# Two graph layers on one core: the biased copy of y folded into a double-buffered y, and a layer norm's scale and shift in three GpSimd instructions

## The chip, the core and the metric

The kernel runs on one NeuronCore of a Trainium2 chip. The metric is the device time of one execution in microseconds. Engines are called as in the profile: PE is the tensor engine, PEld its weight loads, DVE the vector engine, ACT the scalar engine, POOL is GpSimd, SP the engine that issues all DMAs of this kernel. Each engine works through its own list of instructions in order and waits on semaphores; SBUF is the on-chip memory, PSUM holds the results of matmuls.

## The reference

128 images of 128 tokens with 512 features pass two graph layers, each with a residual and a layer norm without weights. Float32 throughout.

```python
x = _layernorm(x + _L0_gnn_ref(x, adj, L0_gnn_weight, L0_gnn_wq, L0_gnn_wk), axis=-1)
x = _layernorm(x + _L1_gnn_ref(x, adj, L1_gnn_Wq, L1_gnn_bq, ..., L1_gnn_Wo, L1_gnn_bo), axis=-1)
...
# layer 0
output, q, k = feature @ weight, feature @ wq, feature @ wk
alpha = jnp.maximum(q @ k^T, 0.0) * (graph != 0)
alpha = jax.nn.softmax(alpha, axis=1)
return alpha @ output
...
# layer 1: 16 heads of 32
q, k, v = heads(x @ Wq + bq), heads(x @ Wk + bk), heads(x @ Wv + bv)
scores = where(mask == 0, -inf, q @ k^T / sqrt(32))
return softmax(scores) @ v @ Wo + bo
```

## The kernel before, in words

Matrices are split into a high and a low float16 part, and a product is three matmuls (high by high, high by low, low by high). The images are worked in 32 groups of four (`GB`). The work is a software pipeline written out by hand: one table for each engine (`PE_ORDER`, `ACT_ORDER`, `DVE_ORDER`, `POOL_ORDER`, `SP_ORDER`) lists the steps of one period as (step, number, age), and `schedule` repeats the table, with an age of 1 meaning the group before. A step waits on semaphores for what it needs; no planner moves anything. One period takes about 76 us and works on up to three groups: layer 0 of a new one, layer 1 of the one before, the end of layer 1 of the one before that.

The steps that matter here, for group g and image k of 0 to 3:

- `g` on PE is the last product of layer 0. `g` on DVE adds x and writes `y_sb` (L828), then takes mean and variance (L831, L833) into `ln0`. `g` on POOL, `scale_and_shift`, turns them into a factor and an offset in four instructions of one column (L891, L892, L894, L896). `norm0` on ACT applies them to `y_sb` in place (L660); `y_parts` makes the high part on ACT (L671) and the low part on POOL (L900), both into `y_p`.
- `yT` on SP transposes `y_p[k]` into `yT[k]` by DMA (L405). The first of the four waits until PE has finished `v` number 3 of the group before, since that is the last reader of the old `yT`.
- On PE, `v` number 0 reads `yT[0]`, and the first `q` reads all four.
- `residual1` on POOL (L916) writes `yb` = y + bias, which `fin` on DVE (L869) adds to the last product of layer 1 much later. `yb` has one buffer for each k, so `residual1` waits for `fin` of the group before (`f_free`). In POOL's table, ("residual1", 3, 1) stands between ("g", 0, 0) and ("g", 1, 0), and DVE's `g` of the next group waits for `residual1` of the last (`yb_ready`), because it overwrites `y_sb`.
- `x_parts` and `xT` do the same for the next group's x: `x_p` is transposed into `xT` (L362), and PE's `t` number 0 waits for all four. The softmax's `p_p` is transposed into `pT`, 16 times for each group (L410).

PE's order from the end of one `v` to the first `q` is: `v` 3 of the old group, `PV` 3, `S` 3, `fin` 0, `v` 0, `q` 0.

Tiles stand in SBUF one behind the other in the order of their declarations, each start rounded up to 32 bytes. What this gives, in bytes from the start of a partition, with the rest from a multiple of 256 in brackets: `mhalf` 68288 (192), `mone` 68320 (224), `x_sb` 68352 (0), `adj01` 78592 (0), `x_p` 80640 (0), `y_p` 88832 (0), `xT` 97024 (0), `yT` 105216 (0), `y_sb` 125792 (96), `v_p` 152672 (96), `yb` 160864 (96), `p_p` 193888 (96), `pT` 202080 (96), `z_sb` 216416 (96). All slices of these that a transpose reads or writes are 2048 bytes long and 2048 apart (`adj01` 1024 in all).

Of the kernel before, what the change touches and what calls it, by code (L numbers as in the profile page):

```python
# [137 lines left out]
def graph_layers(nc, x, adj, w0, wq0, wk0, wq, bq, wk, bk, wv, bv, wo, bo, out):  # L138
# [34 lines left out]
    with ExitStack() as ctx:  # L173
        def sb(name, shape, dt=F32):
            return ctx.enter_context(nc.sbuf_tensor(name, shape, dt))
# [12 lines left out]
        bvc = sb("bvc", [P, KT])  # L188
        bo_all = sb("bo_all", [P, D])
        mhalf = sb("mhalf", [P, 1])  # L190
        mone = sb("mone", [P, 1])


        x_sb = sb("x_sb", [P, X_BUFS, GB, D])
# [17 lines left out]


        v_p = sb("v_p", [P, 2, GB, D], F16)
        yb = sb("yb", [P, GB, D])


        sm = sb("sm", [P, SM_BUFS, 4, P])
# [112 lines left out]
        def raw(words):  # L331
            return words.bitcast(F32).rearrange("p (t o) -> p t o", t=KT)

        raw_q0 = y_sb[:, :, :]
        raw_k0 = yb[:, :, :]
        raw_w = [raw(y_p[:, :, :, :].rearrange("p a b c -> p (a b c)")), raw(v_p[:, :, :, :].rearrange("p a b c -> p (a b c)")),
                 raw(yT[:, :, :, :, :].rearrange("p a b c d -> p (a b c d)")), raw(p_p[:, 0:4, :, :].rearrange("p a b c -> p (a b c)"))]
        raw_o = sm[:, 0:4, :, :].rearrange("p a b c -> p a (b c)")
# [263 lines left out]
        def _(act):  # L602
# [22 lines left out]
            def step(what, k, g):  # L625
# [17 lines left out]
                elif what == "t":  # L643
                    front_hi(bT[:, HI, k, 0:toks])
                    if g == 0 and k < 3:
                        weight_hi(2 + k)
                elif what == "alpha":
                    act.wait_ge(a_maxu, pair(g, k + 1))
                    for n in (2 * k, 2 * k + 1):
                        act.activation(e0[:, n, :], e0[:, n, :], ACT.Exp, bias=st0[:, NMAXU, n:n + 1],  # L650
                                       scale=ALPHA_UNSCALE, accum_out=st0[:, SUM, n:n + 1]).then_inc(a_exp, 1)
                elif what == "p0":
                    act.wait_ge(a_invp, pair(g, k + 1))
                    for n in (2 * k, 2 * k + 1):
                        act.activation(p0[:, HI, n, :], e0[:, n, :], ACT.Copy, scale=st0[:, INVP, n:n + 1]).then_inc(p0hi_ready, 1)
                elif what == "z":
                    front_hi(bT[:, HI, k, 0:toks], 1.0 / P0_SCALE)
                elif what == "norm0":
                    act.wait_ge(shift0, image(g, k + 1))
                    act.activation(y_sb[:, k, :], y_sb[:, k, :], ACT.Identity, bias=ln0[:, k, 10:11],  # L660
                                   scale=ln0[:, k, 9:10]).then_inc(y_ready, 1)
                elif what == "norm1":
                    act.wait_ge(shift1, image(g, k + 1))
                    act.activation(z_sb[:, k % 2, :], z_sb[:, k % 2, :], ACT.Identity, bias=ln1[:, k % 2, 10:11],
                                   scale=ln1[:, k % 2, 9:10]).then_inc(out_ready, 1)
                elif what == "y_parts":
                    act.wait_ge(y_ready, image(g, k + 1))
                    wait(act, yT_turned[k], 16 * g)
                    if g == 0:
                        act.wait_ge(w_split, W0_READY)  # L670
                    act.activation(y_p[:, k, HI, :], y_sb[:, k, :], ACT.Copy).then_inc(yhi_ready, 1)  # L671
                elif what in ("q", "k"):
                    n = int(what == "k")
                    if g == 0 and k == 0:
                        act.wait_ge(bias_ready, 1)
                    elif k == 0:
                        act.wait_ge(s_full, image(g, 0))
                    front_hi(qk[:, n, HI, k, 0:toks], bias=bqk[:, n, k:k + 1])
# [32 lines left out]
        def _(dve):  # L711
# [52 lines left out]
            def step(what, k, g):  # L764
# [58 lines left out]
                        bias_sum()  # L823
                elif what == "g":
                    dve.wait_ge(f_full, jobs_done(g, what, k))
                    if g:
                        dve.wait_ge(yb_ready, image(g - 1, k + 1))
                    dve.scalar_tensor_tensor(out=y_sb[:, k, :], in0=front_bank(g, what, k)[:, :], scalar=1.0 / PROJ,  # L828
                                             in1=x_sb[:, g % X_BUFS, k, :], op0=ALU.mult, op1=ALU.add).then_inc(f_free, 1)
                    dve.wait_ge(f_free, freed(g, what, k))  # L830
                    dve.bn_stats(ln0[:, k, 0:6], y_sb[:, k, :]).then_inc(bn0, 1)  # L831
                    dve.wait_ge(bn0, image(g, k + 1))
                    dve.bn_aggr(ln0[:, k, 6:8], ln0[:, k, 0:6]).then_inc(var0, 1)  # L833
                elif what in ("q", "k"):
# [30 lines left out]
                elif what == "fin":  # L865
# [1 line left out]
                    dve.wait_ge(yb_ready, image(g, k + 1))  # L867
                    wait(dve, out_stored[k % 2], 16 * (image(g, k) // 2))
                    dve.scalar_tensor_tensor(out=z_sb[:, k % 2, :], in0=front_bank(g, what, k)[:, :], scalar=X_SCALE / PROJ,  # L869
                                             in1=yb[:, k, :], op0=ALU.mult, op1=ALU.add).then_inc(f_free, 1)  # L870
                    dve.wait_ge(f_free, freed(g, what, k))
                    dve.bn_stats(ln1[:, k % 2, 0:6], z_sb[:, k % 2, :]).then_inc(bn1, 1)
                    dve.wait_ge(bn1, image(g, k + 1))
# [5 lines left out]
        def _(pool):  # L879
            pool.memset(ident[:, :], 0.0).then_inc(ident_zero, 1)  # L880
            pool.memset(mhalf[:, :], -0.5).then_inc(ident_zero, 1)
            pool.memset(mone[:, :], -1.0).then_inc(ident_zero, 1)
            pool.wait_ge(ident_zero, 3)
            pool.affine_select(out=ident[:, :], in_=ident[:, :], compare_op=ALU.not_equal, fill=1.0,
                               base=0, pattern=[[-1, P]], channel_multiplier=1).then_inc(consts_ready, 1)

            def step(what, k, g):
                def scale_and_shift(ln, eps, shrink, var_ready, moments, rstd, shift, value):

                    pool.wait_ge(var_ready, value)  # L890
                    pool.tensor_scalar(ln[:, 8:9], ln[:, 7:8], eps, shrink, ALU.add, ALU.mult).then_inc(moments, 1)  # L891
                    pool.tensor_tensor(ln[:, 10:11], ln[:, 6:7], mone[:, :], ALU.mult).then_inc(moments, 1)  # L892
                    pool.wait_ge(moments, 2 * value)
                    pool.tensor_tensor(ln[:, 9:10], ln[:, 8:9], mhalf[:, :], ALU.pow).then_inc(rstd, 1)  # L894
                    pool.wait_ge(rstd, value)
                    pool.tensor_tensor(ln[:, 10:11], ln[:, 10:11], ln[:, 9:10], ALU.mult).then_inc(shift, 1)  # L896

                if what == "y_parts":
                    pool.wait_ge(yhi_ready, image(g, k + 1))
                    pool.tensor_tensor(y_p[:, k, LO, :], y_sb[:, k, :], y_p[:, k, HI, :], ALU.subtract).then_inc(ylo_ready, 1)  # L900
                elif what == "nm":
                    pool.wait_ge(einv_ready, softmax(g, k + 1))
                    n = softmax(g, k) % E_BUFS
# [4 lines left out]
                elif what == "fin":  # L908
                    scale_and_shift(ln1[:, k % 2, :], EPS * X_SCALE ** 2, 1.0, var1, moments1, rstd1, shift1, image(g, k + 1))
                elif what == "residual1":  # L910
                    pool.wait_ge(y_ready, image(g, k + 1))
                    if g:
                        pool.wait_ge(f_free, freed(g - 1, "fin", k))
                    else:
                        pool.wait_ge(bo_ready, 1)
                    pool.tensor_tensor(yb[:, k, :], y_sb[:, k, :], bo_all[:, :], ALU.add).then_inc(yb_ready, 1)  # L916

            run_steps(pool_steps, step)

# [23 lines left out]
```

## Time and profile before

| | |
|---|---|
| time, median of 3 runs | 2504.98 us (2504.72 to 2505.02) |
| time of the profiled execution | 2507.24 us |
| its span on the core | 2505.4 us |
| mean granted PE clock | 0.993 |
| busy: PE / DVE / ACT / POOL | 2429.6 / 2090.5 / 1963.7 / 1269.8 us |

The span runs from the first to the last instruction of the profiled execution; the other 1.8 us of its time lie around it. PE's busy time holds matmuls that overlap, so 97% says that PE nearly always had work, not that it ran at its peak.

### The profile page before, as it was taken

The numbers are of one execution on the slowest core, as the hardware profiler recorded it, in microseconds if no ns is written. First come the engines' busy times: TensorE is split into PE (matmuls) and PEld (weight loads), VectorE is DVE, ScalarE is ACT, GpSimd is POOL, SyncE is SP. The second block draws the span as 40 slices with busy tenths as digits, with TensorE's granted clock in tenths as the row PEclk, the third lists the DMA queues.
The fourth block names the chain that finished last, engine by engine and source line by source line (L and its number), as shares of the span: only waits on it lengthen the run. The fifth ranks groups of instructions, "written<-read, shape, count | busy, mean of one in ns | idle before, by whom it ended". The sixth has DMA issues, their size and how long they took to land.

```text
span 2505.4 us, 70006 instructions
## 1 busy us (share of the span) xinstructions
PE 2429.6 (97%) x24648; PEld 1248.0 (50%) x24648; DVE 2090.5 (83%) x7508; ACT 1963.7 (78%) x6286; POOL 1269.8 (51%) x1800
## 2 busy tenths in 40 slices
PE   8999999999999999999999999999999999999996
PEld 4444555544555545555445555445555455554453
DVE  5688888888888888888888888888888888888887
ACT  4578877878877888778787778788778887787877
POOL 1255554455554555554555544554544555545555
PEclk9999999999999999999999999999999999999998
DMA  6266655566655676555567556665555665665646
GB/s 179 63 112 119 130 113 110 116 125 119 119 121 98 113 133 123 105 120 114 117 120 129 113 109 115 127 119 119 114 110 110 133 123 105 121 113 117 128 91 119
DMA packets 888046, 293.22 MB, mean 117 GB/s; under 512 B 834832, under 2 KB 851216, under 8 KB 887696
## 3 DMA queue, kind: packets, MB, share of 16 engines
q1 hardware_dynamic: 887696, 288.75, 59.1%
q8 instruction: 196, 3.21, 0.5%
q14 instruction: 154, 1.26, 0.2%
HBM read 49.55 MB, written 33.55 MB: 33 GB/s over the span
## 4 chain that ended last, share of the span: by engine, by line
PE 65%; POOL 11%; DVE 8%; ACT 6%; issue 5%; DMA 4%; SPq 0%; ACTq 0%; POOLq 0%; DVEq 0%
PE ring L428 49%; PE ring L434 7%; POOL y_p L900 4%; DMA yT<-y_p 4%; PE ring L439 3%; PE pv_bank L580 3%; DVE sm L849 3%; ACT e L688 3%; POOL ln L894 2%; PE ring L566 2%; DVE ln L831 2%; DVE y_sb L828 2%; POOL yb L916 2%; POOL ln L896 1%; ACT y_sb L660 1%
## 5 line engine op out<-in xcount | busy, mean ns | idle before, releaser
L904 POOL TENSOR_TENSOR e<-e,einv 128x512 f32<-128x512 f32 x512 | 586.1, 1155 | 967.1 <-DVE einv L860 966.8
L688 ACT ACTIVATE e<-sm,nmax 128x128 f32<-128x128 f32 x2048 | 793.3, 393 | 7.5 <-DVE nmax L849 7.5
L849 DVE CUSTOM_DVE_ANT_0 sm<-ring,maskb 128x128 f32<-128x128 f32 x2048 | 461.2, 282 | 35.4 <-PE ring L566 35.3
L714 DVE SCALAR_TENSOR_TENSOR p_p<-e,p_p 128x512 f16<-128x512 f32 x512 | 447.1, 879 | 49.7 <-ACT p_p L698 47.9
L698 ACT ACTIVATE p_p<-e 128x512 f16<-128x512 f32 x512 | 316.2, 625 | 182.4 <-DMA pT<-p_p 139.7
L688 ACT ACTIVATION_READ_ACCUMULATOR e<-sm,nmax 128x1 f32 x2048 | 394.5, 193 | 0.0
L428 PE MATMUL ring<-yT,W_Q 128*128 128x512 f16 x1536 | 349.4, 381 | 30.8 <-DMA yT<-y_p 30.8
L428 PE MATMUL ring<-W_V,yT 128*128 128x512 f16 x1536 | 350.3, 381 | 6.3 <-DMA yT<-y_p 5.5
L428 PE MATMUL ring<-xT,W_A 128*128 128x512 f16 x1536 | 347.5, 379 | 0.7 <-DMA xT<-x_p 0.7
L428 PE MATMUL ring<-yT,W_K 128*128 128x512 f16 x1536 | 341.9, 379 | 0.0
L434 PE MATMUL ring<-W_O,oT 128*128 128x512 f16 x1024 | 247.2, 385 | 10.7 <-ACT oT L705 9.3
L428 PEld LDWEIGHTS ring<-yT,W_Q 128*128 128x128 f16 x1536 | 146.1, 98 | 217.0 <-issue 48.3
L434 PE MATMUL ring<-W,bT 128*128 128x512 f16 x1024 | 242.2, 379 | 0.0
L428 PEld LDWEIGHTS ring<-yT,W_K 128*128 128x128 f16 x1536 | 148.9, 98 | 184.9 <-issue 8.7
L428 PEld LDWEIGHTS ring<-W_V,yT 128*128 128x128 f16 x1536 | 148.0, 98 | 185.6 <-DMA yT<-y_p 13.0
L428 PEld LDWEIGHTS ring<-xT,W_A 128*128 128x128 f16 x1536 | 144.8, 98 | 175.0 <-DMA xT<-x_p 2.9
L660 ACT ACTIVATE y_sb<-y_sb,ln 128x512 f32<-128x512 f32 x128 | 104.5, 816 | 153.1 <-POOL ln L896 153.1
L837 DVE SCALAR_TENSOR_TENSOR qk<-ring,bqk,qk 128x512 f16<-128x512 f32 x256 | 181.7, 744 | 39.4 <-ACT qk L632 39.1
L916 POOL TENSOR_TENSOR yb<-y_sb,bo_all 128x512 f32<-128x512 f32 x128 | 177.8, 1389 | 52.2 <-DVE z_sb L869 52.2
L630 ACT ACTIVATE bT<-ring 128x512 f16<-128x512 f32 x256 | 151.8, 593 | 54.4 <-PE ring L428 45.5
L714 DVE SCALAR_TENSOR_TENSOR bT<-ring,bT 128x512 f16<-128x512 f32 x256 | 171.8, 687 | 13.9 <-ACT bT L630 13.9
L632 ACT ACTIVATE qk<-ring,bqk 128x512 f16<-128x512 f32 x256 | 167.1, 679 | 19.9 <-PE ring L428 16.1
(90 smaller groups left out, 3611.0 us busy)
## 6 DMA issues: line engine op xcount, KB each, us to landing
x_sb<-in_x SPq DMA_DIRECT2D x128, 256.0 KB, 2.6
out_x<-z_sb SPq DMA_DIRECT2D x128, 256.0 KB, 3.0
adj_i<-in_adj SPq DMA_DIRECT2D x32, 256.0 KB, 3.0
pT<-p_p SPq DMA_TRANSPOSE x512, 3.3
xT<-x_p SPq DMA_TRANSPOSE x128, 2.9
yT<-y_p SPq DMA_TRANSPOSE x128, 2.9
y_sb<-in_L_gnn_wq SPq DMA_DIRECT2D x1, 1024.0 KB, 5.6
yb<-in_L_gnn_wk SPq DMA_DIRECT2D x1, 1024.0 KB, 7.9
```

The costliest lines, as they stand in the source:

```text
L428: mm = pe.matmul(bank, left(a), right(b), start=(k == 0 and n == 0), stop=(k == of - 1 and n == 2))
L434: pe.matmul(bank, left(a), right(b), start=(k == 0 and n == 0), stop=False)
L630: i = act.activation(dst, src, ACT.Copy, scale=scale)
L632: i = act.activation(dst, src, ACT.Identity, bias=bias, scale=scale)
L660: act.activation(y_sb[:, k, :], y_sb[:, k, :], ACT.Identity, bias=ln0[:, k, 10:11], scale=ln0[:, k, 9:10]).then_inc(y_ready, 1)
L688: act.activation(e1[:, softmax(g, k) % E_BUFS, h, :], sm[:, softmax(g, k) % SM_BUFS, h, :], ACT.Exp, scale=-1.0, bias=nmax[:, softmax(g, k ...
L698: act.activation(p_p[:, softmax(g, k) % P_BUFS, HI, :], e1[:, softmax(g, k) % E_BUFS, :, :].rearrange("p h m -> p (h m)"), ACT.Copy, scale ...
L714: return dve.scalar_tensor_tensor(out=dst, in0=src, scalar=scale, in1=hi, op0=ALU.mult, op1=ALU.subtract)
L837: dve.scalar_tensor_tensor(out=qk[:, n, LO, k, 0:toks], in0=front_bank(g, what, k)[:, 0:toks], scalar=bqk[:, n, k:k + 1], in1=qk[:, n, HI, ...
L849: last = dve.tensor_tensor_reduce(out=sm[:, softmax(g, k) % SM_BUFS, h, :], in0=s_bank(g, n, quad)[:, h * P:(h + 1) * P], in1=maskb[:, n, ...
L904: pool.tensor_tensor(e1[:, n, :, :], e1[:, n, :, :], einv[:, n, :].unsqueeze(2).to_broadcast([P, 4, P]), ALU.mult).then_inc(e_normed, 1)
L916: pool.tensor_tensor(yb[:, k, :], y_sb[:, k, :], bo_all[:, :], ALU.add).then_inc(yb_ready, 1)
```

## The change

`y_sb` gets two buffers, used by even and odd groups; `yb` and its biased copy are gone. `residual1` adds the bias to `y_sb` in place once `y_parts` has read it, so it waits for `ylo_ready` of its own image in place of `y_ready` and `fin`. DVE's `g` waits for `fin` of two groups back in place of `residual1` of the group before. In `scale_and_shift`, the two multiplications (by -1, then by the factor) become one instruction with a constant and a column as its scalars, and `mone`, the column of -1, goes with its memset. The five order tables are the same.

```diff
-        mone = sb("mone", [P, 1])
...
-        y_sb = sb("y_sb", [P, GB, D])
+        y_sb = sb("y_sb", [P, 2, GB, D])
...
-        yb = sb("yb", [P, GB, D])
...
@@ act, norm0 @@
-                    act.activation(y_sb[:, k, :], y_sb[:, k, :], ACT.Identity, bias=ln0[:, k, 10:11],
+                    act.activation(y_sb[:, g % 2, k, :], y_sb[:, g % 2, k, :], ACT.Identity, bias=ln0[:, k, 10:11],
...
@@ dve, g @@
-                    if g:
-                        dve.wait_ge(yb_ready, image(g - 1, k + 1))
+                    if g > 1:
+                        dve.wait_ge(f_free, freed(g - 2, "fin", k))
...
@@ dve, fin @@
-                                             in1=yb[:, k, :], op0=ALU.mult, op1=ALU.add).then_inc(f_free, 1)
+                                             in1=y_sb[:, g % 2, k, :], op0=ALU.mult, op1=ALU.add).then_inc(f_free, 1)
...
@@ pool, scale_and_shift @@
                     pool.tensor_scalar(ln[:, 8:9], ln[:, 7:8], eps, shrink, ALU.add, ALU.mult).then_inc(moments, 1)
-                    pool.tensor_tensor(ln[:, 10:11], ln[:, 6:7], mone[:, :], ALU.mult).then_inc(moments, 1)
-                    pool.wait_ge(moments, 2 * value)
+                    pool.wait_ge(moments, value)
                     pool.tensor_tensor(ln[:, 9:10], ln[:, 8:9], mhalf[:, :], ALU.pow).then_inc(rstd, 1)
                     pool.wait_ge(rstd, value)
-                    pool.tensor_tensor(ln[:, 10:11], ln[:, 10:11], ln[:, 9:10], ALU.mult).then_inc(shift, 1)
+                    pool.tensor_scalar(ln[:, 10:11], ln[:, 6:7], -1.0, ln[:, 9:10], ALU.mult, ALU.mult).then_inc(shift, 1)
...
@@ pool, residual1 @@
-                    pool.wait_ge(y_ready, image(g, k + 1))
-                    if g:
-                        pool.wait_ge(f_free, freed(g - 1, "fin", k))
-                    else:
+                    pool.wait_ge(ylo_ready, image(g, k + 1))
+                    if g == 0:
                         pool.wait_ge(bo_ready, 1)
-                    pool.tensor_tensor(yb[:, k, :], y_sb[:, k, :], bo_all[:, :], ALU.add).then_inc(yb_ready, 1)
+                    pool.tensor_tensor(y_sb[:, g % 2, k, :], y_sb[:, g % 2, k, :], bo_all[:, :], ALU.add).then_inc(yb_ready, 1)
```

The tiles start elsewhere, in bytes, with the rest from a multiple of 256 in brackets: `x_sb` 68320 (224), `adj01` 78560 (224), `x_p` 80608 (224), `y_p` 88800 (224), `xT` 96992 (224), `yT` 105184 (224), `y_sb` 125760 (64), `v_p` 160832 (64), `p_p` 193856 (64), `pT` 202048 (64), `z_sb` 216384 (64).

POOL's instructions at the place where layer 0 of a group ends, from the `nm` step ahead of `g` 0 to the first `y_parts`, with the semaphores that each waits for. Before (`ln` is the small tile of the layer norm, `e` and `einv` the softmax):

```order
L904 TENSOR_TENSOR e<-e,einv 128x512 [waits einv_ready]
L891 TENSOR_SCALAR ln<-ln 128x1 [waits var0]
L892 TENSOR_TENSOR ln<-ln,mone 128x1
L894 TENSOR_TENSOR ln<-ln,mhalf 128x1 [waits moments0]
L896 TENSOR_TENSOR ln<-ln 128x1 [waits rstd0]
L916 TENSOR_TENSOR yb<-y_sb,bo_all 128x512 [waits f_free,y_ready]
L891 TENSOR_SCALAR ln<-ln 128x1 [waits var0]
L892 TENSOR_TENSOR ln<-ln,mone 128x1
L894 TENSOR_TENSOR ln<-ln,mhalf 128x1 [waits moments0]
L896 TENSOR_TENSOR ln<-ln 128x1 [waits rstd0]
L900 TENSOR_TENSOR y_p<-y_sb,y_p 128x512 [waits yhi_ready]
```

The same place on POOL in the changed kernel:

```order
L900 TENSOR_TENSOR e<-e,einv 128x512 [waits einv_ready]
L888 TENSOR_SCALAR ln<-ln 128x1 [waits var0]
L890 TENSOR_TENSOR ln<-ln,mhalf 128x1 [waits moments0]
L892 TENSOR_SCALAR ln<-ln 128x1 [waits rstd0]
L910 TENSOR_TENSOR y_sb<-y_sb,bo_all 128x512 [waits ylo_ready]
L888 TENSOR_SCALAR ln<-ln 128x1 [waits var0]
L890 TENSOR_TENSOR ln<-ln,mhalf 128x1 [waits moments0]
L892 TENSOR_SCALAR ln<-ln 128x1 [waits rstd0]
L896 TENSOR_TENSOR y_p<-y_sb,y_p 128x512 [waits yhi_ready]
```

Each `g` has one instruction less, and the bias addition stands where it stood but no longer waits for `f_free`.

## Rows read from the trace of the kernel before

**Rows 1.** Head of the page; the granted clock by slices.

```profile
span 2505.4 us, 70006 instructions
...
PEclk9999999999999999999999999999999999999998
```

**Rows 2.** Waits in total: who waited for whom; us, times, longest.

```profile
PE ring L428 <- DMA yT<-y_p: 36.3, 34, 4.8
...
POOL yb L916 <- DVE z_sb L869: 52.2, 31, 2.0
```

**Rows 3.** PE in time order, one period: start, us, group, idle before it.

```profile
1269.36 2.75 PE L428 MATMUL ring<-W_V,yT 128*128 128x512 f16 x12
...
1273.85 1.90 PE L434 MATMUL ring<-W_O,oT 128*128 128x512 f16 x8 [0.17 <-ACT oT L705]
...
1280.11 2.75 PE L428 MATMUL ring<-yT,W_Q 128*128 128x512 f16 x12 [0.91 <-DMA yT<-y_p]
```

**Rows 4.** POOL in time order, the same period.

```profile
1266.20 1.27 POOL L916 TENSOR_TENSOR yb<-y_sb,bo_all 128x512 f32<-128x512 f32 x1 [1.70 <-DVE z_sb L869]
...
1275.95 1.16 POOL L900 TENSOR_TENSOR y_p<-y_sb,y_p 128x512 f16<-128x512 f32 x1 [0.48 <-ACT y_p L671]
```

**Rows 5.** ACT, then DVE, then SP, the same period.

```profile
1273.21 0.58 ACT L705 ACTIVATE oT<-pv_bank 128x512 f16<-128x512 f32 x1
1274.39 0.82 ACT L660 ACTIVATE y_sb<-y_sb,ln 128x512 f32<-128x512 f32 x1 [0.60 <-POOL ln L896]
...
1271.52 0.18 DVE L833 BATCH_NORM_AGGREGATE ln<-ln 128x2 f32<-128x6 f32 x1
...
1272.20 6.16 SPq L405 DMA_TRANSPOSE yT<-y_p  x4
```

**Rows 6.** Groups by line: count, busy us, mean ns, idle before.

```profile
L892 POOL TENSOR_TENSOR ln<-ln,mone 128x1 f32<-128x1 f32 x256 | 69.8, 273 | 20.4
L894 POOL TENSOR_TENSOR ln<-ln,mhalf 128x1 f32<-128x1 f32 x256 | 158.7, 620 | 20.0
```

**Rows 7.** Landing of the DMAs of a line: yT (L405), then pT (L410).

```profile
DMA to landing us min/median/max: 2.7/2.9/4.9
...
DMA to landing us min/median/max: 3.0/3.3/5.7
```

**Rows 8.** DMA in short stretches: one yT; pT alone; one load of x.

```profile
DMA packets 565, 0.14 MB, mean 289 GB/s; under 512 B 565, under 2 KB 565, under 8 KB 565
...
DMA packets 663, 0.17 MB, mean 212 GB/s; under 512 B 663, under 2 KB 663, under 8 KB 663
...
DMA packets 56, 0.11 MB, mean 382 GB/s; under 512 B 0, under 2 KB 0, under 8 KB 56
```

**Rows 9.** First yT of groups 2 and 31: issue and landing.

```profile
L405 SPq DMA_TRANSPOSE yT<-y_p x1: 1238/1238/1238, 207.5 to 207.5; - x1
DMA to landing us min/median/max: 4.5/4.5/4.5
...
L405 SPq DMA_TRANSPOSE yT<-y_p x1: 1238/1238/1238, 2412.6 to 2412.6; - x1
DMA to landing us min/median/max: 4.2/4.2/4.2
```

**Rows 10.** PE's first q of group 2.

```profile
215.45 2.75 PE L428 MATMUL ring<-yT,W_Q 128*128 128x512 f16 x12 [0.59 <-DMA yT<-y_p]
```

**Rows 11.** Last xT of a group on SP; its landing; PE's first t behind it.

```profile
1149.65 1.23 SPq L362 DMA_TRANSPOSE xT<-x_p  x1
...
DMA to landing us min/median/max: 2.7/2.7/2.7
...
1152.81 2.75 PE L428 MATMUL ring<-xT,W_A 128*128 128x512 f16 x12
```

**Rows 12.** PE's longest stall at q, and windows around it with the granted clock (PEclk).

```profile
747.29 4.44 PE L428 MATMUL ring<-yT,W_Q 128*128 128x512 f16 x12 [2.09 <-DMA yT<-y_p]
...
748.00:752.00 4.00, 4.00 (x14) 1.56 (x13) 3.92 (x34) 3.67 (x18) 2.71 (x4) 0.65 1.06 227
```

More of the change, by code:

```diff
@@ L332, in raw @@
             return words.bitcast(F32).rearrange("p (t o) -> p t o", t=KT)
-        raw_q0 = y_sb[:, :, :]
-        raw_k0 = yb[:, :, :]
+        raw_q0 = y_sb[:, 0, :, :]
+        raw_k0 = y_sb[:, 1, :, :]
         raw_w = [raw(y_p[:, :, :, :].rearrange("p a b c -> p (a b c)")), raw(v_p[:, :, :, :].rearrange("p a b c -> p (a b c)")),
@@ L670, in step @@
                         act.wait_ge(w_split, W0_READY)
-                    act.activation(y_p[:, k, HI, :], y_sb[:, k, :], ACT.Copy).then_inc(yhi_ready, 1)
+                    act.activation(y_p[:, k, HI, :], y_sb[:, g % 2, k, :], ACT.Copy).then_inc(yhi_ready, 1)
                 elif what in ("q", "k"):
@@ L825, in step @@
                     dve.wait_ge(f_full, jobs_done(g, what, k))
-                    if g:
-                        dve.wait_ge(yb_ready, image(g - 1, k + 1))
-                    dve.scalar_tensor_tensor(out=y_sb[:, k, :], in0=front_bank(g, what, k)[:, :], scalar=1.0 / PROJ,
+                    if g > 1:
+                        dve.wait_ge(f_free, freed(g - 2, "fin", k))
+                    dve.scalar_tensor_tensor(out=y_sb[:, g % 2, k, :], in0=front_bank(g, what, k)[:, :], scalar=1.0 / PROJ,
                                              in1=x_sb[:, g % X_BUFS, k, :], op0=ALU.mult, op1=ALU.add).then_inc(f_free, 1)
                     dve.wait_ge(f_free, freed(g, what, k))
-                    dve.bn_stats(ln0[:, k, 0:6], y_sb[:, k, :]).then_inc(bn0, 1)
+                    dve.bn_stats(ln0[:, k, 0:6], y_sb[:, g % 2, k, :]).then_inc(bn0, 1)
                     dve.wait_ge(bn0, image(g, k + 1))
@@ L881, in _ @@
             pool.memset(mhalf[:, :], -0.5).then_inc(ident_zero, 1)
-            pool.memset(mone[:, :], -1.0).then_inc(ident_zero, 1)
-            pool.wait_ge(ident_zero, 3)
+            pool.wait_ge(ident_zero, 2)
             pool.affine_select(out=ident[:, :], in_=ident[:, :], compare_op=ALU.not_equal, fill=1.0,
@@ L891, in scale_and_shift @@
                     pool.tensor_scalar(ln[:, 8:9], ln[:, 7:8], eps, shrink, ALU.add, ALU.mult).then_inc(moments, 1)
-                    pool.tensor_tensor(ln[:, 10:11], ln[:, 6:7], mone[:, :], ALU.mult).then_inc(moments, 1)
-                    pool.wait_ge(moments, 2 * value)
+                    pool.wait_ge(moments, value)
                     pool.tensor_tensor(ln[:, 9:10], ln[:, 8:9], mhalf[:, :], ALU.pow).then_inc(rstd, 1)
                     pool.wait_ge(rstd, value)
-                    pool.tensor_tensor(ln[:, 10:11], ln[:, 10:11], ln[:, 9:10], ALU.mult).then_inc(shift, 1)
+                    pool.tensor_scalar(ln[:, 10:11], ln[:, 6:7], -1.0, ln[:, 9:10], ALU.mult, ALU.mult).then_inc(shift, 1)
                 if what == "y_parts":
                     pool.wait_ge(yhi_ready, image(g, k + 1))
-                    pool.tensor_tensor(y_p[:, k, LO, :], y_sb[:, k, :], y_p[:, k, HI, :], ALU.subtract).then_inc(ylo_ready, 1)
+                    pool.tensor_tensor(y_p[:, k, LO, :], y_sb[:, g % 2, k, :], y_p[:, k, HI, :], ALU.subtract).then_inc(ylo_ready, 1)
                 elif what == "nm":
```

## The prediction

> **What bounds the kernel now.** I read the page's head first: the granted clock is full in nearly every slice of a 2505.4 us span [rows 1], so PE's own work sets the pace and what can be won is PE's idle time. The list of waits gives its largest part: 36.3 us in 34 waits for the transpose `yT` [rows 2]. PE's order in time shows where: once a period, at the first `q`, 0.91 us in the period shown; 0.17 us more go at `fin` 0, for `oT` [rows 3]. Of the 36.3 us one wait of 4.8 us belongs to the start, so 31 groups wait 31.5 us, 1.0 us each. The period is 76 us; everything else is hidden behind matmuls.
>
> The chain behind that wait, read back from `q`: the fourth `yT` was issued when POOL's last `y_parts` ended, 1275.95 + 1.16 = 1277.11 [rows 4]; that waited for ACT's `norm0` 3, which began at 1274.39 after 0.60 us of waiting for POOL's layer-norm column [rows 5]; POOL was late because `residual1` 3 had stood 1.70 us waiting for `fin` 3 on DVE [rows 4]. That wait comes 31 times, 52.2 us in all [rows 2].
>
> **The change, part by part.** *The wait at `residual1` 3.* It goes: the bias addition now waits for a low part written a period ago. POOL's chain from there moves forward by 1.70 us, and by one instruction of 273 ns [rows 6] for each of `g` 0 to 3, at most 2.8 us. What is late next is ACT: `norm0` 3 stands behind `o` 0, which needs `PV` 3 (PE begins it when `v` 3 ends, 1269.36 + 2.75 = 1272.1, and it takes 0.8 us). `o` can start near 1272.95 in place of 1273.21, and `norm0` 3 right behind it near 1273.45 in place of 1274.39. POOL's column is ready by then: DVE's variance is there at 1271.70 [rows 5], and two of 0.27 us and one of 0.62 us [rows 6] with their gaps end it near 1272.9. So the fourth `yT` can be issued 0.94 us earlier, at 1276.2. With that alone PE's 0.91 + 0.17 us shrink to about 0.15: 0.93 us in each of 30 groups, 28 us.
>
> *The new instruction* has a column as a scalar, an operand that no POOL row has. The nearest rows are 0.27 us (the one that it replaces, and the one dropped) and 0.62 us, the power [rows 6]. I take 0.27; at 0.62 it ends at 1273.25, still ahead of ACT. Nothing either way. The in-place addition is as long as the old one. The dropped memset, and DVE's `g`, which waited for something long done: nothing.
>
> *The tiles' starts.* This part I price highest. `x_p`, `xT`, `y_p`, `yT` start at multiples of 256 bytes before and 224 past one after; `p_p`, `pT` go from 96 past to 64 past. All three transposes have the same shape and bytes, yet not the same speed: `yT` lands after 2.7 us at best and 2.9 in the median, `pT` after 3.0 and 3.3 [rows 7], and while packets of `yT` run, 289 GB/s pass, while those of `pT` run, 212 [rows 8]. A transpose moves 0.262 MB: 0.91 us against 1.24, a ratio of 1.36. The start is all that I find different. So a shifted start has a price, of 0.33 us at 96 bytes. At 224 bytes it is between two bounds: 0.33 us if a crossed boundary costs the same wherever it lies, and 0.33 x 224/96 = 0.77 us if it goes by the bytes between boundary and start. The lower bound of all is nothing, if something else slows `pT`. I take a value between: a packet of 256 bytes takes 16 x 256 / 289 = 14.2 ns on one of 16 engines for `yT`, 19.3 ns for `pT`; a plain load moves 32 bytes in 16 x 32 / 382 = 1.34 ns [rows 8]; so 96 bytes are 4.0 of the 5.1 ns, 1.1 ns is fixed; 224 bytes give 9.4 + 1.1 = 10.5 ns, and 64 packets 0.67 us. `yT` and `xT` then take 1.58 us.
>
> The Trainium skill, "DMA: Bandwidth & Descriptors", section "How a descriptor splits into AXI transactions", says that a transaction must start on a 256-byte boundary, that bytes fetched ahead of the start are thrown away and still cost beats of 32 bytes. That would be 8 beats for an aligned packet and 11 at 96 bytes, 1.375 times as many, against 1.36 in the trace: they agree. At 224 bytes it is 15 beats; by beats alone a transpose would take 1.70 us, and the sum below would come to about 2610.
>
> *What that does at `yT`.* The four transposes are issued 1.3 us apart or more, the first at 1272.20 [rows 5]. At 0.91 us each they don't queue; at 1.58 they do, and POOL no longer matters. From issue to landing a lone one (2.7 us at best [rows 7]; 2.73 with another digit) has 2.73 - 0.91 = 1.82 us beside its packets, and PE starts 0.25 us after the last landing (issued at 1277.11, landed near 1279.85; `q` starts at 1280.11 [rows 3]). So first issue to `q` is 1.82 + 4 x 1.58 + 0.25 = 8.4 us, against 1280.11 - 1272.20 = 7.9: +0.5. In most groups the first `yT` lands late, 4.2 to 4.5 us after issue [rows 9], since other packets hold one of the 16 engines; I count 21 of groups 1 to 31 whose first or second is so delayed. Today this is hidden: group 2 has its `q` 215.45 - 207.5 = 7.9 us after the first issue too [rows 10]. With a queue behind it, the delay of 1.5 us reaches `q`: 9.9 us, +2.0. Sum: 10 x 0.5 + 21 x 2.0 = 47 us.
>
> *At `xT`.* The last one is issued at 1149.65 and lands after 2.7 us, 0.46 us before PE's first `t` at 1152.81 [rows 11]. Less a short signal that leaves 0.4 us of slack. 0.67 - 0.4 = 0.27 us of stall, 31 times: 9 us, rounded up.
>
> *The clock.* The longest stall at `q` was 2.09 us, and after it the granted clock fell from 2.4 to 1.2 GHz for part of the next 4 us: 12 matmuls took 4.44 us in place of 2.75 [rows 12, 10], 1.7 us. The delayed groups would stall 0.9 + 2.0 = 2.9 us. I put the fall in two thirds of them: 14 x 1.7 = 24 us.
>
> `pT` gets faster by perhaps 0.1 us; ACT's waits for it are off the path.
>
> Sum: 47 + 9 + 24 = +80 us. The profiled execution took 2507.2 us, 2.3 over the median of the runs; 2505 + 80 = **2585 us**.
>
> **The rivals.** *(A) As above:* shifted starts cost more at 224 bytes than at 96, 0.5 to 0.77 us. For it: the rates, and that equal shapes leave little else. Against: one offset seen, the rest is extrapolated. 2545 to 2610. Chance 0.62.
>
> *(B) A crossed boundary costs 0.33 us flat.* First issue to `q` in a quiet group: POOL decides, 1276.2 + 3.06 + 0.25 = 1279.5, a gain of 0.6; in a delayed one 1.82 + 1.5 + 4 x 1.24 + 0.25 = 8.5, a loss of 0.6 or less; `xT` stays inside its 0.4. -6 + 8 to 13: 2507 to 2512, nearly no change. Chance 0.18.
>
> *(C) The start doesn't matter, `pT` is slow for another reason.* Then the first part alone counts: 2505 - 28 = 2477. For it: `pT` runs among softmax traffic. Against: `xT` runs in the midst of that traffic too, and lands in 2.7 us [rows 11] as `yT` does. It decides where a shifted transpose is less than about 0.2 us longer. This is the other side. Chance 0.14.
>
> *(D) The column scalar is slow on POOL*, above 1.5 us: then `norm0` 3 is later than today, +0.5 or more a group, 2520. No POOL row of one column is over 0.62. Chance 0.02. The rest, 0.04, is other layouts' effects.
>
> **How the numbers follow.** Likeliest is A: 2585. The range leaves out C and the rest: 2500 to 2612. A's own range is 2545 to 2610. Less than 0.2% (5 us) can't be told from no change. Faster: C, and 0.03 of B and the rest, 0.17. Same: half of B, 0.10. Slower: 0.73.
>
> **What would show it.** Wait of POOL's addition for `z_sb`: gone, in every case. Landing of `yT` and `xT` at best: 3.4 us in A, 3.0 to 3.1 in B, 2.7 in C. PE's idle time before the first `q`: some 60 to 80 us in all in A, under 10 in C. Idle before the first `t`: 9 us in A. Granted clock below 0.98 in A. `pT` at best 2.9 us if the bytes matter. I am wrong if `yT` still lands in 2.7 us, or if the four overlap so that their lengths don't add up.

## The result, and the profile after

| | before | after |
|---|---|---|
| median of 8 runs each on one chip | 2504.4 us (2502.97 to 2505.02) | 2511.76 us (2509.81 to 2513.18) |
| ratio, 95% interval | | 1.0029 (1.0021 to 1.0038) |
| profiled execution: span, time | 2505.4, 2507.24 us | 2509.5, 2511.25 us |
| mean granted PE clock | 0.993 | 0.994 |

The change makes the kernel 7 us slower. The prediction said 80: the sign was right, and 2511.76 lies in its range, but it is the time of rival B (2507 to 2512), to which it gave 0.18.

The page's head of the changed kernel shows the granted clock as full as in [rows 1].

```profile
span 2509.5 us, 69621 instructions
...
PEclk9999999999999999999999999999999999999998
```

It fell at a `q` once, as before: in the same group as in [rows 12], behind a stall of 2.00 us, the 12 matmuls took 4.44 us in place of 2.75, at a mean granted clock of 0.57 from 748 to 752 us, so mostly at the lower of its levels, 1.2 in place of 2.4 GHz. No other `q` of groups 1 to 31 was slowed in either trace.

```profile
748.05 4.44 PE L426 MATMUL ring<-yT,W_Q 128*128 128x512 f16 x12 [2.00 <-DMA yT<-y_p]
...
748.00:752.00 4.00, 3.95 (x11) 1.50 (x12) 2.92 (x27) 2.57 (x12) 1.28 (x3) 0.57 1.21 236
```

The waits in total (who waited for whom; us, times, longest) answer to [rows 2]. POOL's addition no longer appears among them, ACT waits 85.2 us for the column that `norm0` needs (153.1 before), and PE waits longer for `yT` than before, 52 times in place of 34:

```profile
ACT y_sb L658 <- POOL ln L892: 85.2, 68, 5.0
PE ring L426 <- DMA yT<-y_p: 46.7, 52, 4.9
PEld ring L426 <- DMA xT<-x_p: 14.6, 30, 1.1
```

Grouped by line (busy us, mean ns of one, then PE's idle time before the group and what ended it), PE's waits add up to about the difference of the two spans. Of before, then of after:

```profile
L428 PE MATMUL ring<-W_V,yT 128*128 128x512 f16 x1536 | 350.3, 381 | 6.3 <-DMA yT<-y_p 5.5
L428 PE MATMUL ring<-yT,W_Q 128*128 128x512 f16 x1536 | 349.4, 381 | 30.8 <-DMA yT<-y_p 30.8
L434 PE MATMUL ring<-W_O,oT 128*128 128x512 f16 x1024 | 247.2, 385 | 10.7 <-ACT oT L705 9.3 <-DVE nmax L849 1.4
```

```profile
L426 PE MATMUL ring<-W_V,yT 128*128 128x512 f16 x1536 | 348.7, 380 | 16.8 <-DMA yT<-y_p 16.7
L426 PE MATMUL ring<-yT,W_Q 128*128 128x512 f16 x1536 | 349.1, 380 | 30.0 <-DMA yT<-y_p 30.0
L426 PE MATMUL ring<-xT,W_A 128*128 128x512 f16 x1536 | 347.8, 380 | 1.6 <-DMA xT<-x_p 1.5
L432 PE MATMUL ring<-W_O,oT 128*128 128x512 f16 x1024 | 247.2, 385 | 4.8 <-ACT oT L703 3.4 <-DVE nmax L847 1.3
```

At `v`, `q` and `fin`, PE idles 47.8 us before and 51.6 after, 3.8 more; at `t` 0.9 more (0.7 before). That is 4.7 us, and the spans differ by 4.1 (the medians by 7.4, since the profiled execution before was 2.8 us over its median). The wait for `oT` fell by 5.9 us, the wait at `v` 0 rose by 10.5, the one at `q` nearly stayed. Gains and losses cancel here, and the page alone can't say which part of the change made which.

The landings of the transposes, page of after (median us): `xT` now takes as long as `pT`, which alone was slow in [rows 7], and `yT` longer still.

```profile
pT<-p_p SPq DMA_TRANSPOSE x512, 3.3
xT<-x_p SPq DMA_TRANSPOSE x128, 3.3
yT<-y_p SPq DMA_TRANSPOSE x128, 3.9
```

The period in which [rows 3 to 5] were taken, in the changed kernel, POOL's last low part, then SP's four and its third and fourth issue, then PE:

```profile
1277.60 1.15 POOL L896 TENSOR_TENSOR y_p<-y_sb,y_p 128x512 f16<-128x512 f32 x1 [0.87 <-ACT y_p L669]
...
1274.82 5.37 SPq L403 DMA_TRANSPOSE yT<-y_p  x4
...
1277.48 2.71 SPq L403 DMA_TRANSPOSE yT<-y_p  x2
...
1282.45 2.75 PE L426 MATMUL ring<-yT,W_Q 128*128 128x512 f16 x12 [0.87 <-DMA yT<-y_p]
```

POOL ends 3.93 us after the first issue (4.91 before), and the fourth issue is the last 1.33 us of SP's 5.37. From first issue to `q` it takes 7.63 us here, 7.91 before.

### The profile page after: what moved, and what is told of

The parts are those of the page before. It is cut to its first block, busy times and chain, and to the rows that moved or that the text cites. A ratio compares the mean times of both kernels' runs of the same rounds, so it can differ in the third digit from the quotient of the medians.

```text
span 2509.5 us, 69621 instructions
## 1 busy us (share of the span) xinstructions
PE 2428.5 (97%) x24648; PEld 1246.7 (50%) x24648; DVE 2073.6 (83%) x7508; ACT 1960.6 (78%) x6286; POOL 1233.1 (49%) x1543
## 3 DMA queue, kind: packets, MB, share of 16 engines
q14 instruction: 151, 1.24, 0.2%
## 4 chain that ended last, share of the span: by engine, by line
PE 83%; DMA 6%; ACT 4%; DVE 2%; POOL 2%; issue 2%; SPq 1%; POOLq 0%; ACTq 0%; DVEq 0%
PE ring L426 51%; PE ring L432 17%; PE ring L437 8%; DMA yT<-y_p 4%; PE pv_bank L578 4%; PE ring L564 3%; POOL y_p L896 2%; ACT e L686 1%; DMA pT<-p_p 1%; ACT y_sb L658 1%; ACT y_p L669 1%; DMA xT<-x_p 1%; SPq L403 1%; PE ring L452 1%; DVE p_p L712 0%
## 5 line engine op out<-in xcount | busy, mean ns | idle before, releaser
L712 DVE SCALAR_TENSOR_TENSOR p_p<-e,p_p 128x512 f16<-128x512 f32 x512 | 421.6, 829 | 54.5 <-ACT p_p L696 50.9
L686 ACT ACTIVATION_READ_ACCUMULATOR e<-sm,nmax 128x1 f32 x2048 | 386.9, 189 | 0.0
L426 PE MATMUL ring<-W_V,yT 128*128 128x512 f16 x1536 | 348.7, 380 | 16.8 <-DMA yT<-y_p 16.7
L426 PEld LDWEIGHTS ring<-xT,W_A 128*128 128x128 f16 x1536 | 142.7, 98 | 181.0 <-DMA xT<-x_p 14.6
L910 POOL TENSOR_TENSOR y_sb<-y_sb,bo_all 128x512 f32<-128x512 f32 x128 | 178.7, 1396 | 0.0
L658 ACT ACTIVATE y_sb<-y_sb,ln 128x512 f32<-128x512 f32 x128 | 103.8, 811 | 89.4 <-POOL ln L892 85.2
```

The costliest lines, as they stand in the source:

```text
L426: mm = pe.matmul(bank, left(a), right(b), start=(k == 0 and n == 0), stop=(k == of - 1 and n == 2))
L712: return dve.scalar_tensor_tensor(out=dst, in0=src, scalar=scale, in1=hi, op0=ALU.mult, op1=ALU.subtract)
L910: pool.tensor_tensor(y_sb[:, g % 2, k, :], y_sb[:, g % 2, k, :], bo_all[:, :], ALU.add).then_inc(yb_ready, 1)
```

## The experiments

Times are medians; each ratio is against the kernel before on the same chip, in runs taken together, with its 95% interval. Per-group figures are means over groups 2 to 31, taken from the records of the traces. Where a tile is padded, the tile is never used; it only moves what stands behind it.

### Where the tiles start

```diff
 mhalf = sb("mhalf", [P, 1])
+pad = sb("pad", [P, 8])       # a1: after, x_p, y_p, xT, yT at multiples of 256
+pad = sb("pad", [P, 56])      # a2: the kernel before, all starts as in after
+pad2 = sb("pad2", [P, 40])    # a3: a1, and this behind v_p: p_p, pT at multiples of 256
+pad = sb("pad", [P, 40])      # a4: after, x_p, y_p, xT, yT 128 past one
```

a1, after with aligned tiles:

> The changed kernel with one unused tile of 32 bytes where the column of -1 stood, so that x_p, y_p, xT and yT start at multiples of 256 again; nothing else differs. Theory 1, the tiles' starts are what cost: yT and xT land in 2.7 us at best again, PE's waits for yT fall to 5 to 12 us in all, and the time is 2477 us, within 6, which is the gain of 28 us that the first part of the prediction worked out. Theory 2, something else in the change slows the transposes or PE (the in-place addition, the other traffic): nothing moves, 2512 us and 3.05 to 3.2 us to landing.

a2, before with shifted tiles:

> The kernel before with an unused tile of 224 bytes behind the column of -1, so that every tile from x_sb on starts at the same rest from 256 as in the changed kernel; nothing else differs. Theory 1, the tiles' starts are what cost, at 0.33 us a transpose: yT and xT land in 3.05 us at best, each q comes 0.33 us later behind POOL's chain, 31 times 0.33 = 10 us, 2511 to 2520 us. Theory 2, starts don't matter: 2504 us and 2.7 us to landing.

a3, after with every tile aligned:

> The changed kernel with the 32 bytes of the first run and 160 more behind v_p, so that p_p and pT start at multiples of 256 too. Theory 1, starts: pT lands in 2.7 us at best in place of 3.0, ACT's waits for pT fall from 160 us to 140 or less; the time is that of the first run or up to 5 us less, since those waits are off the path, some 2474 us. Theory 2, pT is slower for its traffic: it still lands in 3.0 us.

a4, after with the tiles at 128:

> The changed kernel with 160 unused bytes, so that x_p, y_p, xT and yT start 128 past a multiple of 256 in place of 224 past one. If the boundary that counts is every 256 bytes and a crossing costs the same wherever it lies: yT lands in 3.05 us at best and the time is that of the changed kernel, 2512 us. If a multiple of 128 is enough: as the first run, 2477 us. If the price goes by the bytes between boundary and start, 128 bytes would be cheaper than 224: 2490 to 2508 us.

| | time | ratio | 95% interval | landing at best / median: xT, pT |
|---|---|---|---|---|
| before | 2504.31 us | | | 2.7 / 2.9, 3.0 / 3.3 |
| after | 2511.76 us | 1.0029 | 1.0021 to 1.0038 | 3.0 / 3.3, 3.0 / 3.3 |
| a1 | 2494.37 us | 0.9959 | 0.9946 to 0.9971 | 2.7 / 2.9, 3.0 / 3.3 |
| a2 | 2522.29 us | 1.0071 | 1.0058 to 1.0084 | 3.1 / 3.3, 3.0 / 3.3 |
| a3 | 2494.82 us | 0.9962 | 0.9949 to 0.9976 | 2.7 / 2.8, 2.7 / 2.8 |
| a4 | 2511.94 us | 1.0033 | 1.0020 to 1.0045 | 3.0 / 3.3, 3.0 / 3.3 |

The landings came as theory 1 says, but a1 is 17 us above its time, and a2 2 us above its range; what holds a1 back is the subject of the sections on the fetch and on SP. The start alone costs 17.4 us in the changed kernel (after against a1) and 18.0 us in the kernel before (a2). It costs the same at 128 as at 224, so bytes between boundary and start don't count: from the trace's landings, 0.3 us for a lone transpose at 64, 96, 128 and 224 alike. a3 makes `pT` as fast as `xT` and so settles what slowed it; it gains no time, though ACT's waits for `pT` fall from 154.8 to 109.7 us; they are off the path, as the prediction had it. Half a microsecond of DMA in windows with a single transpose under way, first `xT` of after, then of a1, shows the rate, as in [rows 8]:

```profile
DMA packets 424, 0.11 MB, mean 217 GB/s; under 512 B 424, under 2 KB 424, under 8 KB 424
```

```profile
DMA packets 570, 0.15 MB, mean 292 GB/s; under 512 B 570, under 2 KB 570, under 8 KB 570
```

One packet of 256 bytes takes 16 x 256 / 217 = 18.9 ns on one of 16 engines at 224 past a boundary, as `pT` had 19.3 ns at 96 past one, and 14.0 ns on it.

### The two halves of the change, and the two sides of a transpose

b1 is the kernel before with only `scale_and_shift` in three instructions (an unused tile stands in the place of `mone`); b2 is the changed kernel with the four instructions and `mone`, so its starts are those of before. b3 and b4 shift one side each: b3 the tiles that a transpose writes (`xT`, `yT`), b4 those that it reads (`x_p`, `y_p`), both by 224.

```diff
 y_p = sb("y_p", [P, GB, 2, D], F16)
+pad2 = sb("pad2", [P, 56])    # b3, on a1
...
 mhalf = sb("mhalf", [P, 1])
+pad = sb("pad", [P, 64])      # b4, on after
...
 y_p = sb("y_p", [P, GB, 2, D], F16)
+pad2 = sb("pad2", [P, 8])     # b4
```

> The kernel before with only the three-instruction scale and shift; 32 unused bytes keep every tile where it was. Theory 1, POOL's chain behind the waiting bias addition sets the fourth yT: each of g 1 to 3 ends 0.27 us earlier, but ACT and the issue queue take over; 0.1 to 0.4 us a group, 2492 to 2501 us. Theory 2, the queue that issues the DMAs already decides in most groups: 2501 to 2505 us.

> Two buffers of y and the bias added in place, but the four-instruction scale and shift with its column of -1, so all the tiles keep the starts of before. Theory 1: the 1.70 us wait alone lets ACT's o 0 decide, as in the first run of the padded kernel, and the fourth instruction is hidden: 2494 us, within 3. If the fourth instruction is not hidden, 2497 to 2501 us.

> The padded changed kernel with another 224 unused bytes behind y_p: x_p and y_p, which the transposes read, stay at multiples of 256, xT and yT, which they write, start 224 past one. If the read side pays: yT and xT land in 2.7 us at best, 2494 us. If the written side pays: 3.05 us and 2512 us. If both pay a part: 2.85 us, near 2503 us.

> The other half: x_p and y_p start 224 past a multiple of 256, xT and yT at one. If the read side pays: yT and xT land in 3.05 us at best, 2512 us. If the written side pays: 2.7 us and 2494 us. If both pay a part: 2.85 us, near 2503 us.

| | time (before 2504.1) | ratio | 95% interval |
|---|---|---|---|
| b1 | 2501.55 us | 0.9988 | 0.9979 to 0.9997 |
| b2 | 2492.16 us | 0.9954 | 0.9940 to 0.9967 |
| b3 | 2491.52 us | 0.9950 | 0.9938 to 0.9963 |
| b4 | 2510.04 us | 1.0024 | 1.0014 to 1.0034 |

The two buffers bring all of the gain (12 us); three instructions bring 2.6 us alone and nothing measurable on top. The new instruction with a column as scalar takes 344 ns, where the one that it replaces took 273 [rows 6]; row of after by line:

```profile
L892 POOL TENSOR_SCALAR ln<-ln 128x1 f32<-128x1 f32 x256 | 88.0, 344 | 26.0
```

b3 is a1, b4 is the changed kernel: only the side that is read pays for its start.

### Is it the instruction fetch?

In a1 the fourth `yT` goes out too late for what POOL does. One group of a1, first POOL, then SP's second issue (it began at 1114.05 and blocks SP until 1116.80) and its third and fourth, then PE:

```profile
1115.54 1.15 POOL L897 TENSOR_TENSOR y_p<-y_sb,y_p 128x512 f16<-128x512 f32 x1 [0.85 <-ACT y_p L670]
...
1112.76 4.04 SPq L404 DMA_TRANSPOSE yT<-y_p  x2
...
1116.84 2.68 SPq L404 DMA_TRANSPOSE yT<-y_p  x2
...
1117.55 2.76 PE L427 MATMUL ring<-W_V,yT 128*128 128x512 f16 x12 [0.62 <-DMA yT<-y_p]
1121.29 1.89 PE L427 MATMUL ring<-yT,W_Q 128*128 128x512 f16 x8 [0.98 <-DMA yT<-y_p]
```

The fourth low part was there at 1116.69, the fourth issue began at 1118.20. DMA from 1112.7 to 1118.7, in 40 slices of 150 ns, shows what happens meanwhile; `q8` is the queue of instructions:

```profile
GB/s 109 191 314 219 218 164 14 0 196 263 271 218 19 0 0 0 0 0 0 2 7 10 10 9 10 189 288 288 265 282 273 292 275 253 158 28 140 270 285 280
...
q8 instruction: 1, 0.02, 1.8%
```

From 1113.9 on, five slices move 967 GB/s x 0.15 us = 0.145 MB, about half of the 0.262 MB of the first `yT`. Then nothing moves for 0.9 us, then 7 to 10 GB/s for some 0.8 us, 7 KB in all, near one engine's sixteenth of that half; only then do all go on. In the same stretch one packet of 16 KB of instructions was on its way (1.73 us by its record, from 1113.97). I read it so: one of the 16 engines holds that packet, does its share of the half behind it, and the rest of the transpose and SP's next issue wait for that engine. The first `yT` lands after 4.7 us, and the issue that hung ends 0.35 us after the flow resumes. In the traces every group with such a packet 1.2 to 2.2 us after its first issue has this delay; from group 2 on, the groups of a1 and c1 that have none between 0.8 and 3.1 us have no second or third issue over 1.31 us. c1 to c3 try to move the packets, by waits repeated at the start of PE's program, which put 64 more instructions into it (69685 in place of 69621 in all on the page of c1); c4 puts in 256, with which the packets on `q8` go from 196 to 197, so I take 64 for a quarter of a packet and 256 for a whole one:

```diff
-            pe.wait_ge(consts_ready, 1)
+            for _ in range(129):        # c1 on a1, c2 on before, c3 on after; c4: 513, on a1
+                pe.wait_ge(consts_ready, 1)
```

> The padded changed kernel with 64 more instructions on PE at its start, all repeated waits on a semaphore already there; from then on PE fetches its code 64 instructions, some 3 us, earlier against its work. Theory 1, the 16 KB packets of PE's code that stand in the way of the first yT in some 20 of 31 groups hold back what the change gains: they now pass ahead of it, the first yT lands in 2.7 to 3.1 us in most groups, the fourth is issued 4.0 us after the first (4.6 now), and the time is 2478 to 2486 us. Theory 2, the packets do no harm and the issue queue is slow by itself: 2492 to 2495 us.

> The kernel before with the same 64 instructions on PE at its start. Theory 1: POOL's low part, 4.9 us after the first yT, decides there, so the code packets are nearly hidden and the time falls by 0 to 6 us, 2498 to 2504 us. Theory 2: 2504 us.

> The changed kernel, its tiles 224 past a multiple of 256 as they are, with the 64 instructions on PE. Theory 1: the code packets' delay adds to four longer transposes today; without it each group gains 0.4 to 0.6 us, 2493 to 2500 us. Theory 2: 2512 us.

> The padded changed kernel with 256 more instructions on PE at its start, one whole packet of code, so that the packets fall where they fell without any. Theory 1: the landings and the groups are those of the padded kernel again, 75.6 us a group, and the time is its 2494 us plus what the longer start costs, 0 to 6 us. If the extra instructions help in another way than by moving the packets, it is as fast as the run with 64.

| | time (before 2502.85) | ratio | 95% interval | period (without the 64 or 256) |
|---|---|---|---|---|
| c1 | 2496.57 us | 0.9975 | 0.9967 to 0.9984 | 75.79 us (75.59) |
| c2 | 2507.31 us | 1.0019 | 1.0010 to 1.0029 | 76.02 us (76.04) |
| c3 | 2514.17 us | 1.0047 | 1.0034 to 1.0060 | 76.27 us (76.21) |
| c4 | 2515.33 us | 1.0050 | 1.0037 to 1.0063 | 75.61 us (75.59) |

I call a group quiet here where neither the second nor the third issue takes 1.5 us or more. In c1 other groups became the quiet ones (5 to 7, 14 to 16, 23 and 24, where a1 has 7 to 9, 16 to 18, 25 to 27), and in c4, a whole packet on, they are those of a1 again. So the hang goes with the place of the packets in PE's code. But there are about as many hangs as before (22 of 30 groups in c1, 21 in a1), no period got shorter, and theory 1's gain did not come in c1 or c3: no run took the packets away, and how one holds up a transpose remains my reading. The 22.8 us by which c4 is above a1 (by the ratios) are its longer start: its first `q` begins 22.4 us later. Of the 4 us or so that c1 to c3 lose the start is some 2 us (2.3, 1.5 and 1.8 at the first `q`); the rest I have not traced, and the profiled execution of c1 was 3.8 us over its median, so its 75.79 us show no longer period.

What a group takes where nothing hangs can be read in a1. In group 16 the first issue and `q` are 7.05 us apart, as in groups 7 (7.05) and 25 (7.07); the mean over the groups is 7.80.

```profile
1264.39 1.24 SPq L404 DMA_TRANSPOSE yT<-y_p  x1
...
1271.44 2.75 PE L427 MATMUL ring<-yT,W_Q 128*128 128x512 f16 x12 [0.29 <-DMA yT<-y_p]
```

### Is it SP?

So the transposes were thinned out instead. From the second group on, `yT` 0 (in d2 also `yT` 1) isn't transposed any more: PE reads the first group's and doesn't wait for it. The rest, POOL's work included, stays.

```diff
-                elif what == "yT":
+                elif what == "yT" and g and k < 1:     # d2: k < 2
+                    pass
+                elif what == "yT":
...
-                    elif k == 0:
+                    elif k == 1:                       # waits for v 3 of the group before
```

d1 is a1, d3 the changed kernel, d4 the kernel before, each with three transposes; d2 is a1 with two.

> The change with its tiles at multiples of 256, and from the second group on yT 0 isn't transposed any more (PE reads the first group's; no wait for it at v 0). Theory S: with all starts aligned, what holds the fourth yT back is no engine but SP, which needs 1.3 us for each issue and up to 2.3 us for the second or third while the first transpose hangs behind other packets: issued at +4.6 us on average, though POOL has its data at +3.94. With three to issue, the last goes out when POOL's low part ends, near +4.0 in every group, 0.6 us earlier; 30 groups, up to 18 us, and the 9.7 us before v 0 go too: 2467 to 2478 us. Rival P: POOL's chain or the landing itself is the limit; then only the wait at v 0 goes: 2484 to 2489 us.

> As d1, and yT 1 isn't transposed either. Theory S: the queue on SP is gone with one transpose fewer already, so this is within 4 us of d1, 2465 to 2478 us, the last yT issued near +4.0. Rival Q: each transpose in flight slows the last one's landing on its own (it lands after 2.95 us with four); then d2 is another 5 us or more below d1.

> The changed kernel as it is (starts 224 bytes past a multiple of 256), yT 0 left out from the second group on. Theory S: the shifted start costs mostly because four transposes of 1.24 us queue behind one another; with three, the last goes out near +4.0 in place of +4.55 and lands after 3.1 in place of 3.5 us: 0.5 + 0.4 us in 30 groups, 27 us at most, of which PE's wait before v 0, 16.8 us, is another part: 2468 to 2485 us, at most 8 us above d1. Rival: the shift costs by the landing alone, and d3 stands 17 us above d1 as the changed kernel does above its aligned form.

> The kernel before, yT 0 left out from the second group on. Theory S: there POOL decides when the fourth goes out (+4.93 of a mean of 5.00 us), so a free SP gives nothing at q; only the 6.3 us before v 0 go, and 2 us at most from the rest: 2495 to 2500 us. If it falls by more than 12 us, SP was the limit in the kernel before as well.

| | time (before 2502.38) | ratio | 95% interval | PE idle at v, q (by line) | last issue after first | POOL's last low part | last one lands after |
|---|---|---|---|---|---|---|---|
| before | 2502.38 us | | | 6.3, 30.8 us | 5.00 us | 4.92 us | 2.84 us |
| d4 | 2500.27 us | 0.9992 | 0.9983 to 1.0002 | 4.6, 27.9 | 4.20 | 4.17 | 2.75 |
| after | 2511.76 us | 1.0029 | 1.0021 to 1.0038 | 16.8, 30.0 | 4.55 | 4.01 | 3.47 |
| d3 | 2491.12 us | 0.9955 | 0.9940 to 0.9969 | 4.5, 26.2 | 4.05 | 3.97 | 3.29 |
| a1 | 2494.37 us | 0.9959 | 0.9946 to 0.9971 | 9.7, 23.3 | 4.59 | 4.00 | 2.95 |
| d1 | 2474.43 us | 0.9887 | 0.9871 to 0.9904 | 4.7, 9.7 | 4.05 | 3.98 | 2.77 |
| d2 | 2471.20 us | 0.9875 | 0.9860 to 0.9890 | 4.8, 2.9 | 2.09 | 2.05 | 2.75 |

(In d4 and d2 the first one still issued waits for its own data, so their times count from a later point.) With one issue fewer SP sends the last `yT` when POOL is done with it, 0.54 us earlier than in a1, some 16 us in 30 groups; the last one also lands 0.18 us sooner, up to 5 us more. PE's idle time of a1, then of d1, shows it at `q`, 23.3 to 9.7 us:

```profile
L427 PE MATMUL ring<-W_V,yT 128*128 128x512 f16 x1536 | 349.1, 380 | 9.7 <-DMA yT<-y_p 9.1
L427 PE MATMUL ring<-yT,W_Q 128*128 128x512 f16 x1536 | 347.4, 379 | 23.3 <-DMA yT<-y_p 22.9 <-issue 0.4
L433 PE MATMUL ring<-W_O,oT 128*128 128x512 f16 x1024 | 245.7, 383 | 4.4 <-ACT oT L704 3.2 <-DVE nmax L848 1.2
```

```profile
L429 PE MATMUL ring<-W_V,yT 128*128 128x512 f16 x1536 | 349.8, 381 | 4.7 <-DMA yT<-y_p 4.7
L429 PE MATMUL ring<-yT,W_Q 128*128 128x512 f16 x1536 | 347.9, 379 | 9.7 <-DMA yT<-y_p 8.6 <-issue 1.1
```

The same group as above in d1, SP and then PE: the second issue still hangs, for 1.84 us, but now ends before POOL's 1109.42, and `q` waits 0.20 us in place of 0.98.

```profile
1107.43 1.84 SPq L406 DMA_TRANSPOSE yT<-y_p  x1
...
1109.45 1.23 SPq L406 DMA_TRANSPOSE yT<-y_p  x1
...
1112.45 1.89 PE L429 MATMUL ring<-yT,W_Q 128*128 128x512 f16 x8 [0.20 <-DMA yT<-y_p]
```

d1 came as theory S said. d4, where POOL is the limit, is 2 us below before, which is not clear of noise (0.9983 to 1.0002): a free SP can't help there. Against each other, d4 and d1 tell what the change is worth with room on SP and aligned tiles: 2500.27 - 2474.43 = 25.8 us. d2 is 3.2 us below d1, within S, and its last one lands as soon (2.75 against 2.77 us): no second price for a third transpose in flight. d3 contradicts my expectation: I had put most of the shift's cost down to four transposes queueing. With three it is still 2491.12 - 2474.43 = 16.7 us, as the rival said; the last one goes out at the same 4.05 us and lands 0.52 us later, 16 us in 30 groups. Of the 0.52 us, 0.3 to 0.4 are the price of a lone transpose (3.1 against 2.7 us at best); the rest I have not traced.

## Why the prediction was wrong

Its own steps, in their order:

- **"The wait at `residual1` 3. It goes":** right. POOL's 52.2 us are gone, `norm0` 3 begins 0.95 us earlier in the median (2.19 to 1.24 us after the first issue), POOL's last low part is there 0.91 to 0.97 us earlier, where 0.94 was said.
- **"So the fourth `yT` can be issued 0.94 us earlier ... 28 us":** this step failed. The fourth goes out 0.41 us earlier in a1 (5.00 to 4.59) and the gain is 10 us. The step holds only where no issue hangs: in groups 7, 16 and 25 of a1 `q` stands 7.05 to 7.07 us after the first issue, against 7.91 before. The low part is now due at 3.94 us after the first issue in most groups (4.00 in the mean), and three issues back to back take just that long, 3 x 1.33: the "issued 1.3 us apart or more" that I had counted as free leaves SP no slack. In a1 the second or third issue takes 1.55 to 2.75 us in two groups of three, and such delays before lay mostly hidden behind POOL's 4.91 us. I had counted those 21 groups, but charged them only with the queue of shifted transposes. At `v` 0 PE, which waits 6 us less for `oT`, runs into the late first `yT`: 3.4 us more in a1, 10.5 in after. d1 against d4 shows that nearly all of the 28 us were there (25.8) for an SP with room.
- **"The new instruction ... I take 0.27":** it takes 0.34 us, inside the bounds of 0.27 and 0.62, with no effect on the path; ACT is behind something else by then, as said.
- **"At 224 bytes it is between two bounds ... 0.67 us":** this step failed too, and it is the one that made the forecast. The price is the lower of the two, flat: landing 3.0 us at 224, 128, 96 and 64 bytes alike, 19 ns a packet at 224 and at 96. Dividing the 5.1 ns into 4.0 by bytes and 1.1 fixed rested on a plain load's rate; only one offset had been seen. The Trainium skill, "DMA: Bandwidth & Descriptors", section "How a descriptor splits into AXI transactions", says that a descriptor's first transaction starts at the 256-byte boundary below its start and that the bytes ahead of the start still cost beats; by my estimate from it a packet of 256 bytes costs 11 beats at 96 bytes and 15 at 224. The runs agree with the 11 (292 against 217 GB/s is 1.35, 11 to 8 is 1.375) and contradict the 15, as the rate at 224 is that at 96. Why the price is flat no run shows. That only the side read pays, was in no step: the prediction named both.
- **"Sum: 10 x 0.5 + 21 x 2.0 = 47 us":** worked out from 1.58 us for each; at 1.24 us the shift costs 17.4 us in all, `xT` included. The form of the sum was off as well: it isn't the queue of four but the last one's own landing that counts (d3). In quiet groups `q` stands 7.63 us after the first issue (the period shown), where rival B had said 7.3 and the forecast 8.4.
- **`xT`, 9 us:** PE's wait at `t` rose by 0.9 us, its weight loads' from 2.9 to 14.6 us under running matmuls. The shift there stays inside the 0.4 us of slack, as in B.
- **The clock, 24 us:** this step failed with the one above. It wanted stalls of 2.9 us in the delayed groups; the longest at a `q` of groups 1 to 31 is 2.13 us, all but six are below 1.3, and the granted clock fell at one `q`, as it did before (4.44 us for 12 matmuls in both). So the term is 0 and not 24 us.
- **`pT`:** unchanged at 64 bytes (3.3 us in the median), where "faster by perhaps 0.1" was said.

So +7 = -10 (first part, a1) + 17 (flat price, a1 to after), where the prediction had -28 for the first part alone and +80 in all. B had the price of a lone transpose right; that its 2507 to 2512 was met is partly luck. It gave a quiet group 7.3 us from first issue to `q`, where groups 7, 8, 16 and 25 take 7.57 to 7.66, and a delayed one 8.5, where the 24 groups whose first or second `yT` lands after 4.1 us or more take 8.37 in the mean; and it left out `v` 0.

What stays open: how the 16 KB packet makes SP's issue hang, and what the hangs cost. Moving the packets by a quarter moved the pattern and not its size, a whole packet brought it back, and no run took the packets away.

The best version for use is the change with 32 bytes of padding behind `mhalf` (a1 0.9959, b3 0.9950): 10 to 12 us below the kernel before and 17 to 20 below the changed kernel. b2 (0.9954), two buffers with the old four instructions, keeps the starts of before without any padding and is as fast.

## What to carry to other kernels

A tile that is taken out moves every tile behind it; before counting what the edit does, list the new starts of all tiles that DMA transposes read, and pad them back. When a chain is shortened that ends in several DMA issues, compare the new time of the last datum with the time that the issues alone take, with their slow cases. And where a price is known at one size only, the flat reading deserves as much chance as the proportional one.

## What the runs showed of the hardware

- A DMA transpose of 128 x 1024 float16 whose source starts off a multiple of 256 bytes lands 0.3 us later (3.0 against 2.7 us at best), whatever the offset (64, 96, 128 or 224 bytes); it moves 217 (at 224 bytes) or 212 (at 96) in place of 292 GB/s. The start of its destination has no effect (b3).
- SP takes 1.23 us to issue such a transpose, 1.31 to 1.34 back to back, and up to 2.75 us while an earlier one stands still halfway (a1), with the DMA engines idle for some 0.9 us of it. Which groups hang goes with the place of the 16 KB instruction packets in PE's code (a1, c1, c4).
- POOL's `tensor_scalar` of one column takes 344 ns in the changed kernel (404 ns in b1) with a column as its second scalar; the product of two columns took 273 ns.
